# Two graph-attention layers: one low half moved from VectorE to GpSimd in the first layer, another order of work in both

**Trace summary.** One profiled execution on the slowest core, in us unless ns is written; L12 is line 12 of the kernel. 1 busy time (PEld: TensorE's weight loads), 2 busy tenths in 40 slices (PEclk: granted clock), 3 DMA queues, 4 the chain that ended last, 5 costly groups with the idle time before them and its releaser, 6 DMA issues. The chain is left out here.

```text
span 935.5 us, 36815 instructions
## 1 busy us (share of the span) xinstructions
PE 887.0 (95%) x11700; PEld 704.9 (75%) x11700; DVE 878.6 (94%) x2963; ACT 828.1 (89%) x1800; POOL 736.9 (79%) x872
## 2 busy tenths in 40 slices
PE   7798999999999999999999999899999999999985
PEld 4577777777777777877777777678888888878874
DVE  6989999999999999999999999989999999999994
ACT  4988899999999999999999988878998989898983
POOL 5667888788788788878878886567888878888874
PEclk9999999999999999999999999999999999999997
DMA  6679896777778687687777897867776767667782
GB/s 197 105 134 152 136 151 136 159 150 140 153 150 156 135 160 151 133 163 148 145 152 149 145 143 131 135 130 121 144 151 137 147 139 145 148 140 150 144 131 78
DMA packets 476182, 133.66 MB, mean 143 GB/s; under 512 B 454880, under 2 KB 475872, under 8 KB 476128
## 3 DMA queue, kind: packets, MB, share of 16 engines
q1 hardware_dynamic: 476128, 132.97, 74.3%
HBM read 16.25 MB, written 8.39 MB: 26 GB/s over the span
## 5 line engine op out<-in xcount | busy, mean ns | idle before, releaser
L909 ACT ACTIVATE prob<-score_ps,low_max 128x256 f32<-128x256 f32 x768 | 310.3, 486 | 19.2 <-DVE low_max L1182 15.1
L1182 DVE CUSTOM_DVE_ANT_0 score_ps<-score_ps,mask 128x256 f32<-128x256 f32 x768 | 301.0, 452 | 6.0 <-PE score_ps L1349 3.9
L1269 PE MATMUL work_ps<-hT,w_hi 128*128 128x256 f16 x1536 | 261.2, 273 | 14.6 <-DVE qk_lo L1034 12.3
L1269 PE MATMUL work_ps<-hT,w_lo 128*128 128x256 f16 x768 | 209.8, 273 | 0.0
L1269 PEld LDWEIGHTS work_ps<-hT,w_hi 128*128 128x128 f16 x1536 | 141.1, 98 | 44.7 <-DVE qk_lo L1034 20.3
L710 POOL TENSOR_TENSOR attn_split<-attn,attn_split 128x512 f16<-128x512 f32 x95 | 110.5, 1163 | 68.8 <-ACT attn_split L859 68.8
L726 POOL TENSOR_TENSOR prob_split<-prob,prob_split 128x512 f16<-128x512 f32 x96 | 111.4, 1160 | 60.5 <-ACT prob_split L893 60.4
L813 ACT ACTIVATE qk_hi<-work_ps 128x512 f16<-128x512 f32 x192 | 115.3, 600 | 39.8 <-PE work_ps L1269 38.8
L1269 PE MATMUL work_ps<-wo_hi,attnT 128*128 128x256 f16 x768 | 139.2, 276 | 2.2 <-DMA attnT<-attn_split 0.7
L1269 PE MATMUL work_ps<-w_hi,hT 128*128 128x512 f16 (+1 forms) x512 | 134.1, 327 | 0.6 <-DVE qk_lo L1034 0.6
L1034 DVE SCALAR_TENSOR_TENSOR qk_lo<-work_ps,qk_hi 128x512 f16<-128x512 f32 x192 | 130.3, 679 | 4.0 <-ACT qk_hi L813 3.8
(11 more groups left out here) (96 smaller groups left out, 2581.5 us busy)
## 6 DMA issues: line engine op xcount, KB each, us to landing
mid<-in_x SPq DMA_DIRECT2D x32, 256.0 KB, 3.0
out<-y_out SPq DMA_DIRECT2D x32, 256.0 KB, 2.3
adj_in<-in_adj SPq DMA_DIRECT2D x64, 64.0 KB, 2.1
oddT<-prob_split SPq DMA_TRANSPOSE x191, 3.2
attnT<-attn_split SPq DMA_TRANSPOSE x95, 3.1
evenT<-even_split SPq DMA_TRANSPOSE x64, 3.3
hT<-h_split SPq DMA_TRANSPOSE x63, 3.3
mid<-in_wqkv SPq DMA_DIRECT2D x4, 192.0 KB, 4.3
```

Of the source, the lines that this page charges most:

```text
L909: e = nc.scalar.activation(prob[p % 2][b][:, qt, :], score_ps[p % 2][b][:, qt * NODES:(qt + 1) * NODES], ACT.Exp, bias=low_max[:, p % 2, b ...
L1182: e = nc.vector.tensor_tensor_reduce(sc, sc, mask[g.par][:, qt, :], -SCALE, BIG, ALU.add, ALU.min, low_max[:, p % 2, b, qt:qt + 1])
L1269: m = nc.tensor.matmul(dst, a, b, start=n == 0, stop=n == len(mms) - 1)
```

**Timings so far.**

| what | value |
|---|---|
| median of 3 runs | 937.5 us (936.48 to 938.54) |
| the profiled execution's own time | 937.2 us |
| its span, first to last instruction | 935.5 us |
| TensorE (PE) busy | 887.0 us, 95% |
| VectorE (DVE) busy | 878.6 us, 94% |
| ScalarE (ACT) busy | 828.1 us, 89% |
| GpSimd (POOL) busy | 736.9 us, 79% |
| granted TensorE clock, mean | 0.992 of full speed |

**Task.**

```python
def layernorm(x, eps=1e-5):                      # over the last axis
    return (x - mean(x)) / sqrt(var(x) + eps)

# x (32, 256, 256) f32, adj (32, 256, 256) bool
def layer0(x):                                   # 8 heads of 64
    h = layernorm(x) * gamma + beta
    q, k, v = split(h @ w_qkv.T)                 # heads of 64
    s = where(adj | eye, q @ k.T * 64 ** -0.5, -1e9)
    return (softmax(s) @ v) @ w_out.T + b_out

def layer1(x):                                   # 4 heads of 64
    q, k, v = x @ Wq, x @ Wk, x @ Wv
    s = where(adj, q @ k.T * 64 ** -0.5, -finfo.max)
    return (softmax(s) @ v) @ Wo + bo

x = layernorm(x + layer0(x))
x = layernorm(x + layer1(x))
```

**Patch.** In the first layer the low half of moved pair 1 (`even_split`, 128x512) is made by GpSimd, ahead of its low half of the odd head of pair 1; VectorE keeps that of pair 3. Beside that the calls of an iteration are put in another order on SyncE, GpSimd, ScalarE and VectorE in both layers. TensorE's order changes in fact only in the second layer (in the first, `transpose_even` of pairs 1 and 3 does nothing): both pairs' scores come first, then the transposes of the graph before's second pair, then the first projection, and the values of its first pair come after that. There, too, VectorE makes the low half of the first pair's turned head (`even_low`) at the start of the next iteration rather than at the end of its own.

```diff
--- before.py
+++ after.py
@@ -52,6 +52,7 @@
 PEEL = 4
 KEEP_BUSY = 6
 WARM_UP, WARM_AGAIN = 30, 4
+POOL_MOVED = (1,)
 MOVED = ((1, 3), ())
 POOL_ODD = ((1, 3), (0,))
 
@@ -591,33 +592,34 @@
                     for p in (0, 2):
                         if p == 2:
                             transpose_attention(last, 1)
+                        if p == 0:
+                            if not it.fixed or it.j >= -1:
+                                load_input(Graph(it, 3))
                         transpose_odd(Graph(it, 0), p)
                         if p == 2:
                             transpose_input(Graph(it, 2))
+                            load_adjacency(Graph(it, 2))
                         if p == 0:
-                            if not it.fixed or it.j >= -1:
-                                load_input(Graph(it, 3))
-                            transpose_attention(last, 0)
                             transpose_even(Graph(it, 0), p + 1)
                         transpose_odd(Graph(it, 0), p + 1)
+                        if p == 0:
+                            transpose_attention(last, 0)
                         if p == 2:
                             transpose_even(Graph(it, 0), p + 1)
-                        if p == 0:
-                            load_adjacency(Graph(it, 2))
                 else:
                     p = 0
                     if Graph(it, -2).layer is LAYER1:
                         transpose_attention(Graph(it, -2), 0)
+                    transpose_input(Graph(it, 2))
+                    transpose_odd(Graph(it, 0), p)
                     load_adjacency(Graph(it, 2))
-                    transpose_odd(Graph(it, 0), p)
                     if last.layer is LAYER0:
                         transpose_attention(last, 0)
-                    transpose_input(Graph(it, 2))
+                    load_input(Graph(it, 3))
+                    if last.layer is LAYER0:
+                        transpose_attention(last, 1)
                     transpose_odd(Graph(it, 0), p + 1)
                     store(finished_graph(it))
-                    if last.layer is LAYER0:
-                        transpose_attention(last, 1)
-                    load_input(Graph(it, 3))
                 if it.fixed and it.j == -2:
                     load_late()
                 if it.fixed and it.j == PEEL - 1:
@@ -725,6 +727,15 @@
                 pool.wait_ge(odd_hi_done, g.pair(p) + 1)
                 nc.gpsimd.tensor_tensor(prob_split[p % 2][:, 1], prob[p % 2][1][:, :, :], prob_split[p % 2][:, 0],
                                         ALU.subtract).then_inc(odd_lo_done[p % 2], 1)
+
+            def moved_low(g, p):
+
+                if not g.live or p not in POOL_MOVED:
+                    return
+                k = g.which(p)
+                pool.wait_ge(even_hi_done[k], g.n + 1)
+                nc.gpsimd.tensor_tensor(even_split[k][:, 1], prob[p % 2][0][:, :, :], even_split[k][:, 0],
+                                        ALU.subtract).then_inc(even_lo_done[k], 1)
 
             def masks(it):
 
@@ -773,10 +784,11 @@
                     split_attention(last, 0)
                     add_bias(last)
                     masks(it)
+                    moved_low(Graph(it, 0), 1)
                     odd_low(Graph(it, 0), 1)
-                    split_attention(last, 1)
                     if after_next.live and after_next.layer is LAYER0:
                         affine(after_next)
+                    split_attention(last, 1)
                     finish_statistics(finished_graph(it))
                     split_input(after_next)
                     odd_low(Graph(it, 0), 3)
@@ -784,12 +796,12 @@
                     if Graph(it, -2).layer is LAYER1:
                         split_attention(Graph(it, -2), 0)
                     split_input(after_next)
+                    add_bias(last)
                     if last.layer is LAYER0:
                         split_attention(last, 0)
+                    finish_statistics(finished_graph(it))
                     odd_low(Graph(it, 0), 0)
-                    finish_statistics(finished_graph(it))
                     masks(it)
-                    add_bias(last)
                     if last.layer is LAYER0:
                         split_attention(last, 1)
 
@@ -962,49 +974,48 @@
                         if p == 0:
                             split_attention(last, 0)
                         exponentials(Graph(it, 0), p, 0)
-                        exponentials(Graph(it, 0), p, 1)
                         high_parts(it, 2 * p)
                         split_weights(it, p)
+                        exponentials(Graph(it, 0), p, 1)
+                        even_high(Graph(it, 0), p)
                         odd_high(Graph(it, 0), p)
-                        even_high(Graph(it, 0), p)
+                        even_high(Graph(it, 0), p + 1)
                         high_parts(it, 2 * p + 1)
                         exponentials(Graph(it, 0), p + 1, 0)
                         if p == 2:
                             split_input(Graph(it, 2))
                         exponentials(Graph(it, 0), p + 1, 1)
-                        even_high(Graph(it, 0), p + 1)
-                        high_parts(it, 2 * p + 2)
                         split_weights(it, p + 1)
-                        odd_high(Graph(it, 0), p + 1)
-                        if p == 2:
-                            moved_high(Graph(it, 0), p + 1)
                         if p == 0:
                             moved_high(Graph(it, 0), p + 1)
-                        high_parts(it, 2 * p + 3)
+                        high_parts(it, 2 * p + 2)
+                        odd_high(Graph(it, 0), p + 1)
                         if p == 0:
                             norm_input(Graph(it, 2))
                         if p == 2:
+                            moved_high(Graph(it, 0), p + 1)
                             finish_output(finished_graph(it), (0,))
                             finish_output(finished_graph(it), (1,))
+                        high_parts(it, 2 * p + 3)
                 else:
                     p = 0
                     split_attentions(it, 0)
+                    if Graph(it, -1).layer is LAYER1:
+                        even_high(*pairs_back(it, p + 1, 2))
                     split_input(Graph(it, 2))
+                    high_parts(it, 2 * p)
                     exponentials(Graph(it, 0), p, 0)
                     exponentials(Graph(it, 0), p, 1)
-                    if Graph(it, -1).layer is LAYER1:
-                        even_high(*pairs_back(it, p + 1, 2))
-                    high_parts(it, 2 * p)
+                    high_parts(it, 2 * p + 1)
                     odd_high(Graph(it, 0), p)
                     even_high(Graph(it, 0), p)
-                    high_parts(it, 2 * p + 1)
                     exponentials(Graph(it, 0), p + 1, 0)
+                    high_parts(it, 2 * p + 2)
                     exponentials(Graph(it, 0), p + 1, 1)
-                    high_parts(it, 2 * p + 2)
-                    high_parts(it, 2 * p + 3)
-                    split_attentions(it, 1)
                     odd_high(Graph(it, 0), p + 1)
                     finish_output(finished_graph(it), (0, 1))
+                    split_attentions(it, 1)
+                    high_parts(it, 2 * p + 3)
 
             over_graphs(act, iteration)
 
@@ -1141,7 +1152,7 @@
 
             def moved_low(g, p):
 
-                if not g.live or not g.moved(p):
+                if not g.live or not g.moved(p) or p in POOL_MOVED:
                     return
                 k = g.which(p)
                 dve.wait_ge(even_hi_done[k], g.n + 1)
@@ -1215,45 +1226,44 @@
                         mask_pair(Graph(it, 0), p)
                         low_parts(it, 2 * p - 1)
                         mask_pair(Graph(it, 0), p + 1)
+                        invert_sums(*pairs_back(it, p, 2))
                         low_parts(it, 2 * p)
                         split_weights(it, p)
-                        invert_sums(*pairs_back(it, p, 2))
                         normalise_pair(*pairs_back(it, p, 2))
+                        odd_low(Graph(it, 0), p)
+                        even_low(Graph(it, 0), p)
                         low_parts(it, 2 * p + 1)
-                        odd_low(Graph(it, 0), p)
                         if p == (0 if it.fixed and it.j == FIRST_J else 2):
                             input_statistics(Graph(it, 3))
-                        even_low(Graph(it, 0), p)
+                        invert_sums(*pairs_back(it, p + 1, 2))
                         odd_low(Graph(it, 0), p + 1)
                         even_low(Graph(it, 0), p + 1)
-                        invert_sums(*pairs_back(it, p + 1, 2))
                         low_parts(it, 2 * p + 2)
+                        output_statistics(it, 2 * p + 2)
                         normalise_pair(*pairs_back(it, p + 1, 2))
```

(26 more changed lines are left out.)

**After the run.** Change in run time: +1.3%.

The changed kernel takes 947.8 us (median of 4 runs, 945.9 to 956.4) against 937.8 us before: a ratio of 1.0126, 95% interval 1.0063 to 1.0188. It is slower by 10 us. The profiled execution took 945.9 us, its span 943.8 us. Busy times moved little as totals: TensorE 885.1 us, VectorE 872.2, ScalarE 832.9, GpSimd 769.3. The two layers went opposite ways.

What follows compares the result with a forecast made beforehand. VectorE was taken to set the first layer's pace at about 17.9 us a graph, TensorE beneath at 17.2. At most 22 us, counted as about 13, plus 0 to 2 in the second layer, gave 923 us, 80% range 911 to 938.

Steps and rivals of the forecast that it cites:

- The second layer's work isn't reduced; I count 0 to 2 us gained.: Second layer: TensorE busy 99.48 of 100 us; scores side by side may save small issue gaps or cost waits; 0 to 2 us gained.
- VectorE sets the pace, TensorE's own work is close beneath, at 17.2 us.: First layer: VectorE bounds a graph at about 17.9 us; TensorE can give back only 0.69 us, at most 22 us in all.
- The change takes 749 ns a graph from VectorE.: First layer: one subtraction of 749 ns a graph leaves VectorE, whose 0.75 us is on the path.
- GpSimd can take it.: First layer: GpSimd's 1.96 us a graph of waiting for ScalarE's attention copy can hold the new subtraction of about 1160 ns.
- The named way to slower: Second layer: TensorE waits for VectorE's later low half in `probT_ps`, 0.6 us a graph or 19 us, ending about 943; slower 0.17.

**Why the prediction was wrong.**

**The outcome.** A gain to 923 us was forecast, 13 us of it from the first layer and 0 to 2 from the second; the kernel went from 937.8 to 947.8 us. The first layer gained 2.8 us (18.07 to 17.98 us a graph), the second lost 14.5 (9.55 to 10.00 us a graph).

**The main cause.** In the second layer the new order on VectorE puts the residual of the output product ahead of the low half of the second pair's odd head. SyncE, which issues its transfers in order, holds the odd transpose for that half, then the store, then the transpose of the attention, and the next output product on TensorE needs that attention. So each output product waits, by way of VectorE's and SyncE's queues, for the one before: a loop of 9.24 to 10.83 us in the 23 turns that the trace shows from 656 to 884 us, where a graph takes about 9.5 once the loop is open. SyncE's wait for that low half rose from 0.68 to 1.76 us a graph, and TensorE's for the attention from next to nothing to 0.66. With the residual put back behind the mask, and nothing else, the kernel took 932.6 us, 15.2 less. With only the store moved behind the attention's transpose on SyncE, it took 934.3 us; that leaves VectorE's order as it is, so it is the queue and not the late mask that costs the time in the steady turns. The four graphs from 644 us on, some 5 us of the loss, are mended by the residual's place alone, not by the store's; what the late landings there have to do with it isn't shown.

**"The second layer's work isn't reduced; I count 0 to 2 us gained."** This is the step that failed most. It summed TensorE's waits as they were, when the output product's wait for the attention stood at 0.3 us in all, and took a wait that isn't there for slack that can't run out. The chain from the normalised values to the landed attention goes through ScalarE, GpSimd and SyncE within one turn; the slack of each link has to be read from starts (the attention's transpose moved from 4.05 to 5.24 us after the scores), for every link that the reordering touches. Before, the attention landed only 1.1 to 1.6 us ahead of its use, and the new order starts its transpose 1.19 us later.

**"VectorE sets the pace, TensorE's own work is close beneath, at 17.2 us."** This step mis-sized what TensorE could give back, and put what the new order costs TensorE elsewhere at nothing. 17.2 came from 0.69 us of idle in TensorE's weight loads. Before the change the matmuls at that stop look so:

```profile
402.66 0.27 PE L1269 MATMUL work_ps<-hT,w_lo 128*128 128x256 f16 x1
403.37 0.39 PE L1269 MATMUL work_ps<-hT,w_hi 128*128 128x256 f16 x2 [0.43 <-DVE qk_lo L1034]
```

Over 17 graphs these two start 0.68 us apart on the mean, where their like start 0.11 apart: the stop costs 0.57 us a graph. After the change they start 0.39 apart, so 0.30 of it was won, and 0.06 ahead of a pair's values, near the 0.4 forecast (13 / 32). But a graph shortened by 0.09 only: by the starts TensorE lost 0.27 us a graph in the steps from the values to what follows them, the transposes of an even head or the next projection. What it waits for there isn't known. And the 0.28 that is left of the stop stayed when VectorE's remaining low half was brought down to 692 ns and its busy share to 94.3%; a graph then took 18.03 us, with another wait at the values.

**"The change takes 749 ns a graph from VectorE."** Mis-sized: it took 0.27 us. Groups of 200 to 500 us after the change:

```profile
L1159 DVE TENSOR_TENSOR even_split<-prob,even_split 128x512 f16<-128x512 f32 x17 | 20.9, 1232 | 0.1
...
L737 POOL TENSOR_TENSOR even_split<-prob,even_split 128x512 f16<-128x512 f32 x17 | 19.7, 1159 | 0.0
```

Two low halves cost VectorE 25.5 us in 17 graphs before; the one that is left costs 20.9, so (25.5 - 20.9) / 17 = 0.27. It grew from 749 to 1232 ns: in all 17 graphs it now starts inside a GpSimd operation (below).

**"GpSimd can take it."** Right: it is busy 89.14 of 100 us in the first layer, its low half takes 1159 ns where 1160 was expected, and the wait for ScalarE's copy of the attention that it was to fill is gone there. With VectorE keeping that half under the new order, the kernel took 971.4 us, so the move itself is worth having; the new order needs it.

**The named way to slower** was a wait on the one `probT_ps` buffer, 19 us, ending at 943 us. The layer was right, the mechanism wrong, and that the time came near was luck: no wait for that buffer's low half shows in the second layer after the change; the loss was the attention's transpose. It was rated at 0.17, too little for a layer where TensorE was busy 99.48 of 100 us and had only to lose. With the residual put back behind the mask the change gains some 5 us, so the 923 us were out of reach even without the loop.

**What to carry to other kernels.**

Where every engine's order is fixed, a reordering has to be read as a graph of loops: for each value, follow it through the queues to the next turn and add up starts, in-order transfers included; a loop longer than the fullest engine's work per turn sets the pace, however idle each link looks. A transfer that nobody waits for isn't proof of slack: measure how long before its use it lands. And before work is taken from an engine, ask what the next engine can give back: read it from the starts of its matmuls, not from idle weight loads, and look where else the new order will make it stop.

**What the runs showed of the hardware.**

**VectorE and GpSimd block each other.** The changed kernel's first layer, time-ordered rows of both engines:

```profile
402.11 1.23 DVE L1159 TENSOR_TENSOR even_split<-prob,even_split 128x512 f16<-128x512 f32 x1
...
401.63 1.16 POOL L728 TENSOR_TENSOR prob_split<-prob,prob_split 128x512 f16<-128x512 f32 x1 [0.58 <-ACT prob_split L905]
402.75 0.65 POOL L671 TENSOR_TENSOR x_stats_vpe<-x_stats_mv,eps_t 128x2 f32<-128x2 f32 x1
```

VectorE's subtraction starts inside GpSimd's and lasts 1.23 us; with GpSimd's moved to a later place it took 692 ns. It ends about 0.55 us after GpSimd's (403.34 against 402.79), and GpSimd's next, on two columns, lasts 0.65 us where the like one of the output statistics takes 0.195. The time appears as a longer busy span, not as idle. The Trainium skill, "SBUF — State Buffer", section "Who interferes with whom", says that a VectorE instruction with two SBUF inputs contends with a GpSimd instruction that reads SBUF, and that the order of issue decides which of the two blocks. These rows agree: VectorE's, which began second, took 1231 ns in place of 692, and GpSimd's small one, which began second in its turn, 0.65 us in place of 0.195.

**A wait holds all that stands behind it on SyncE.** Each DMA transpose keeps SyncE's row busy about 1.24 us and lands about 3.1 us after its issue (4.85 once at the second layer's start), and the store behind the odd transpose delayed the attention's by about 0.7 us a turn (2.74 against 2.05 us) though nothing depends on it. The Trainium skill, "DMA: Bandwidth & Descriptors", section "Anatomy of one DMA — SWDGE (gpsimd) path", notes that a semaphore wait happens on the issuing sequencer before dispatch. The changed kernel's turn agrees: GpSimd had the attention's low half ready at 809.95 us, and its transpose was issued at 811.90, behind the odd transpose, which had waited for VectorE, and the store.
